# Flamingo block with mixture of experts: two groups of four PSUM banks, row-tile steps in neighbouring pairs

**Trace summary.** One profiled execution on the slowest core, in us unless ns is written; L12 is line 12 of the kernel. 1 busy time (PEld: TensorE's weight loads), 2 busy tenths in 40 slices (PEclk: granted clock), 3 DMA queues, 4 the chain that ended last, 5 costly groups with the idle time before them and its releaser, 6 DMA issues.

```text
span 1143.9 us, 35984 instructions
## 1 busy us (share of the span) xinstructions
PE 1098.1 (96%) x12925; PEld 835.1 (73%) x12926; DVE 822.3 (72%) x2359; ACT 706.0 (62%) x1242; POOL 266.3 (23%) x372
## 2 busy tenths in 40 slices
PE   7999999999999999999999999999949999999976
PEld 4676767777777677777677777767728999999965
DVE  6656577777777777777777688888875666666646
ACT  4676777777777777777777777776633343343313
POOL 1001212222222222222211320314331222222224
PEclk9999999999999999999999999999978999999989
DMA  5032302331111111111110210111215322222237
GB/s 163 27 108 72 91 6 86 98 93 40 53 46 40 49 40 53 36 36 39 41 31 26 71 40 20 31 35 40 67 36 174 94 72 70 70 74 66 68 138 272
DMA packets 53550, 77.35 MB, mean 68 GB/s; under 512 B 10560, under 2 KB 37568, under 8 KB 53280
## 3 DMA queue, kind: packets, MB, share of 16 engines
q1 hardware_dynamic: 43392, 52.39, 15.7%
q0 software_dynamic: 6096, 15.66, 4.1%
q10 hardware_dynamic: 3920, 7.34, 1.9%
HBM read 51.32 MB, written 24.05 MB: 66 GB/s over the span
## 4 chain that ended last, share of the span: by engine, by line
PE 88%; issue 5%; DMA 2%; POOL 2%; DVE 2%; ACT 0%; SPq 0%; ACTq 0%; DVEq 0%; POOLq 0%
PE bank L1295 14%; PE quad L1305 11%; PE bank L1495 10%; PE quad L1507 10%; PE quad L1317 8%; PE bank L1395 7%; PE sums L1328 6%; PE bank L1442 4%; PE quad L1314 3%; PE bank L1288 3%; PE bank L1431 3%; PE bank L1463 2%; PE bank L1328 2%; PE bank L1412 1%; DMA join_in<-kept_dram 1%
## 5 line engine op out<-in xcount | busy, mean ns | idle before, releaser
L774 ACT ACTIVATE probs<-quad 125x1792 f32<-125x1792 f32 (+1 forms) x128 | 213.2, 1665 | 101.9 <-PE quad L1317 101.2
L1044 DVE TENSOR_REDUCE row_max_A<-quad 112x2 f32<-112x750 f32 x128 | 120.4, 940 | 95.2 <-PE quad L1305 93.8
L852 ACT ACTIVATE scored_half<-quad 112x750 bf16<-112x750 f32 (+1 forms) x160 | 131.5, 822 | 43.5 <-PE quad L1305 43.3
L881 ACT ACTIVATE tile_w<-hidden_w 128x1024 f32 x63 | 66.6, 1057 | 98.2 <-PE bank L1495 91.8
L1495 PE MATMUL bank<-tile_inT,tile_w 128*128 128x128 f32 x1008 | 124.8, 278 | 0.0
L1046 DVE TENSOR_REDUCE row_max_A<-scored_half 112x2 f32<-112x750 bf16 x128 | 118.9, 929 | 4.9 <-ACT scored_half L852 4.1
L1495 PEld LDWEIGHTS bank<-tile_inT,tile_w 128*128 128x128 f32 x1008 | 119.7, 195 | 0.1
L1507 PE MATMUL quad<-output_w,hiddenT 128*128 x504 | 119.4, 380 | 0.1
L1305 PE MATMUL quad<-kT_A,qT_A 32*112 32x375 f32 x1024 | 115.2, 519 | 0.3 <-DVE row_max_A L1044 0.2
L1234 DVE TENSOR_SCALAR hiddenT<-bank,hidden_b 128x128 f32<-128x128 f32 x252 | 71.1, 344 | 51.7 <-PE bank L1495 49.7
L735 POOL DMA_INDIRECT kept_dram<-tile_out,take_back x63 | 61.0, 968 | 185.5 <-DVE tile_out L1255 180.4
(11 more groups left out here) (239 smaller groups left out, 1998.1 us busy)
## 6 DMA issues: line engine op xcount, KB each, us to landing
ctxT<-in_ctxT_dram SPq DMA_DIRECT2D x32, 375.0 KB, 3.4
tile_in<-sent_dram SPq DMA_DIRECT2D x63, 129.0 KB, 2.1
join_in<-kept_dram SPq DMA_DIRECT2D x14, 512.0 KB, 5.7
hidden_w<-in_hidden_w_dram SPq DMA_DIRECT2D x8, 512.0 KB, 4.6
output_w<-in_output_w_dram SPq DMA_DIRECT2D x8, 512.0 KB, 4.8
x_in<-in_x_dram SPq DMA_DIRECT2D x32, 112.0 KB, 2.3
x_res<-in_x_dram SPq DMA_DIRECT2D x32, 112.0 KB, 2.1
x_dram<-x_shift SPq DMA_DIRECT2D x32, 112.0 KB, 3.3
```

Of the source, the lines that this page charges most:

```text
L774: act.activation(probs[0:rows, t.buffer("probs", step), :, :], quad[0:rows, :, 0:U * T], ACT.Exp, scale=SCALE).then_inc(taken[kind_of(step ...
L852: act.activation(scored_half[:, t.buffer("half", step), 0:RT // 2 * n].rearrange("t (r s) -> t r s", s=n), quad[0:T, RT // 2:RT, 0:n], ACT ...
L1044: dve.tensor_reduce(row_max["A"][:, i:P // 2:ROWS], quad[0:T, 0:RT // 2, 0:S], AX_X, ALU.max).then_inc(taken[kind], 1)
```

**Old kernel.**

- time, median of 3 runs: 1144.48 us
- runs: 1144.48, 1144.37, 3758.41 us
- span of the profiled execution: 1143.9 us
- PE / PEld / DVE / ACT busy: 1098.1 / 835.1 / 822.3 / 706.0 us

**Task.**

```python
def _L0_xattn_ref(q, k, v, Wq, bq, Wk, bk, Wv, bv, Wo, bo):
    qh = _heads(q @ Wq.T + bq)
    kh = _heads(k @ Wk.T + bk)
    vh = _heads(v @ Wv.T + bv)
    scores = jnp.einsum('bhqd,bhkd->bhqk', qh, kh) / np.sqrt(HD).astype(np.float32)
    probs = jax.nn.softmax(scores, axis=-1)
    out = jnp.einsum('bhqk,bhkd->bhqd', probs, vh)
    ...
    return out @ Wo.T + bo
...
attn_out = _attention(src, Wq, bq, Wk, bk, Wv, bv, Wo, bo)
x = _ln(src + attn_out, ln1_g, ln1_b)
ff = _moe(x, gW, gb, W1, b1, W2, b2)
return _ln(x + ff, ln2_g, ln2_b)
...
x = x + jnp.tanh(g_xattn[0]) * _L0_xattn_ref(_layernorm(x, axis=-1), ctx_1024, ctx_1024, ...)
x = x + jnp.tanh(g_ffn[0]) * _L0_ffn_ref(_layernorm(x, axis=-1), ...)
```

**Patch.**

**Banks.** `quad`, the three banks and `sums` are replaced by two equal groups, `quad0` and `quad1`, of four banks each. A new function `places()` walks the order once and says where each step writes. One group is the working group of the N and C steps, which rotate over its four banks, beginning with the third. An R step takes the other group. If a second R step follows with no N or C step between, it takes the working group, and the first step's group becomes the working group of what follows. `bank_free` waits for the reader of everything that stood in the banks to be written, bank by bank.

**Maxima.** The 4 x 375 columns of an item's maxima go into three fills of 500 columns (`PIECES`: 375+125, 250+250, 125+375) in place of four of 375. Each fill is reduced in pieces of 125 into `part_max`; a further small reduction (semaphore `folded`) makes the row maxima from 12 pieces. ScalarE's copy of two banks becomes two copies of one bank each, for `M.max` and `X.max`, each with its own count in `copied`, so that a bank comes free alone.

**Weighted values.** `B.pv0` to `B.pv2` become one step `B.pv` after all three `B.s`; it writes a bank of the working group like any other.

**Order.** `FIRST`, `ORDER` and `LAST` are written anew; the body has turns 14 to 24. A stage's wait for its weights, which stood at the first step of an item's stage F or C, stands at the steps that read them. The two constants `bxv_columns` and `bsv_columns` lie in `hidden_w`, whose load waits for `W.fold` too. The expert stage and the join use the same number of banks, taken out of the two groups.

Counted over the whole attention stage: R steps, 288 before and 256 now; runs of neighbouring R steps on TensorE, 288 before (each a single one) and 146 now (110 pairs, 36 single ones). Boundaries between N and C steps: 21 before, 33 now. TensorE steps after the last `B.pv`: 40 before, 51 now (4 and 5 `E.oN`, 2 and 4 `X.max`, 2 and 3 `C.v` among them).

TensorE, a stretch of one turn before, `A.v0`, `M.max0`, `A.xT`, `A.v1`, `X.max`, `B.pv2`, `D.pv`, `B.s0`, `E.rank`: `kT_A,qT_A` is `M.max`, `kT_C,qT_C` is `X.max`, the rows with `maxT_A` and the next are one `B.s`, `probs` rows are `B.pv` and `D.pv`.

```diff
+    def places(self):
+
+        banks, freed, holds, work, at, behind = {}, {}, {}, 0, 0, None
+        for use in self.program:
+            kind = kind_of(use[1])
+            if kind in QUADS:
+                quad = 1 - work
+                if behind is not None:
+                    quad, work, at = 1 - behind, behind, 0
+                mine, behind = [(quad, i) for i in range(RT)], quad
+            elif kind in BANKS:
+                mine, behind = [(work, (at + RT // 2) % RT)], None
+                at += 1
+            else:
+                continue
+            banks[use] = mine
+            freed[use] = [(holds[k], k[1]) for k in mine if k in holds]
+            for k in mine:
+                holds[k] = use
+        return banks, freed
...
-ORDER = [
-    "A.k0", "N.load+2", "N.ctx+2", "E.send-4", "M.max1-1", "F.aT-1", "A.k1", "M.max2-1", "E.copy-3", "E.aT-2",
...
+ORDER = """
+    A.v0-2 A.k0-1 X.max-2 C.bias-3 B.s2-2 F.oN-2 M.mT-2 A.k1-1 A.v1-2 E.aT-3 F.res-2 X.mT-2 F.aT-2 E.send-6 M.max0-1
+    D.s-2 E.copy-5 B.pv-2 E.pick-5 F.load-1 E.norm-4 M.max1-1 B.s0-1 E.oN-2 C.yT-2 C.v-3 N.load+2 F.out-2 E.rank-5
+    A.q C.qk0-2 C.qk1-2 E.gate-4 E.out-3 M.max2-1 F.shift-4 N.ln+1 B.s1-1 N.ctx-1 F.norm-2 D.pv-2 A.xT+1""".split()
...
-        banks = [ctx.enter_context(nc.psum_tensor(f"bank{i}", [P, BANK], F32)) for i in range(3)]
-        quad = ctx.enter_context(nc.psum_tensor("quad", [P, RT, BANK], F32))
-
-        sums = ctx.enter_context(nc.psum_tensor("sums", [P, BANK], F32))
+        quads = [ctx.enter_context(nc.psum_tensor(f"quad{i}", [P, RT, BANK], F32)) for i in range(2)]
...
+        def bank_free(pe, t, step):
+
+            counts = {}
+            for (b, s), i in ATTENTION.freed.get((t.base, step), []):
+                kind, n = kind_of(s), Turn(ATTENTION, b).count(s)
+                by = taken
+                if kind in copied and i >= RT // 2:
+                    by, n = copied, copies(n, i)
+                counts[by[kind]] = max(counts.get(by[kind], 0), n)
+            for by, n in counts.items():
+                pe.wait_ge(by, n)
...
-                        n = S if s == "M" else U * T
-                        act.activation(scored_half[:, t.buffer("half", step), 0:RT // 2 * n].rearrange("t (r s) -> t r s", s=n),
-                                       quad[0:T, RT // 2:RT, 0:n], ACT.Copy).then_inc(copied[kind], 1)
+                        n = KEYS if s == "M" else U * T
+                        for i in range(RT // 2):
+                            act.activation(scored_half[:, t.buffer("half", step), i * n:(i + 1) * n], bank[0:T, RT // 2 + i, 0:n],
+                                           ACT.Copy).then_inc(copied[kind], 1)
...
+                        dve.tensor_reduce(part_max[:, 0:RT // 2, f:f + RT], bank[0:T, 0:RT // 2, 0:KEYS].rearrange("t r (j s) -> t r j s", s=SC),
+                                          AX_X, ALU.max).then_inc(taken[kind], 1)
...
+                            dve.tensor_reduce(row_max["A"][:, :].rearrange("t (r w) -> t r w", w=ROWS)[:, :, 0:U],
+                                              part_max[:, :, :].rearrange("t r (u j) -> t r u j", j=NSC), AX_X, ALU.max).then_inc(folded, 1)
...
-                        maxima(t, "M", index_of(step)).then_inc(made[kind], 1)
+                        at = 0
+                        for u, first, last in PIECES[index_of(step)]:
+                            mm = maxima(t, "M", bank, u, first, last, at)
+                            at += last - first
+                        mm.then_inc(made[kind], 1)
...
-                        of = step.replace(".pv", ".s")
-                        pe.wait_ge(taken["B.s"], t.count(of))
+                        pe.wait_ge(taken["B.s"], t.item("B", NSC, NSC))
                         pe.wait_ge(taken["A.v"], t.item("B", 2, 2))
-                        if index_of(step) == 0 and t.later("B", 1):
-                            pe.wait_ge(taken["B.pv"], t.item("B"))
-                        weigh(t, of, "A", SC, sums).then_inc(made[kind], 1)
+                        weigh(t, [f"B.s{j}" for j in range(NSC)], "A", SC, bank).then_inc(made[kind], 1)
```

More of the change, by code:

```diff
@@ L112, in __init__ @@
             self.starts.setdefault(use[1][0], use)
+        self.banks, self.freed = self.places()
         self.uses = {}
@@ L236 @@
-BEGIN, END = 10, 24
+QUADS = {"M.max", "X.max", "B.s", "D.s"}
+BANKS = {"A.k", "A.v", "A.xT", "A.q", "M.mT", "B.pv", "F.oN", "F.aT", "F.out", "C.yT", "C.qk", "C.v",
+         "X.mT", "W.gate", "W.fold", "E.oN", "E.aT", "E.out", "E.rank", "D.pv"}
+KEYS = RT * SC
+PIECES = [[(u, max(0, f * KEYS - u * S), min(S, (f + 1) * KEYS - u * S)) for u in range(U)
+           if u * S < (f + 1) * KEYS and (u + 1) * S > f * KEYS] for f in range(U * S // KEYS)]
+ORDER = """
+    A.v0-2 A.k0-1 X.max-2 C.bias-3 B.s2-2 F.oN-2 M.mT-2 A.k1-1 A.v1-2 E.aT-3 F.res-2 X.mT-2 F.aT-2 E.send-6 M.max0-1
+    D.s-2 E.copy-5 B.pv-2 E.pick-5 F.load-1 E.norm-4 M.max1-1 B.s0-1 E.oN-2 C.yT-2 C.v-3 N.load+2 F.out-2 E.rank-5
+    A.q C.qk0-2 C.qk1-2 E.gate-4 E.out-3 M.max2-1 F.shift-4 N.ln+1 B.s1-1 N.ctx-1 F.norm-2 D.pv-2 A.xT+1""".split()
@@ L240 @@
     ORDER,
-    {"bank": (3, {"A.k", "A.v", "A.xT", "A.q", "M.mT", "F.oN", "F.aT", "F.out", "C.yT", "C.qk", "C.v",
-                  "X.mT", "W.gate", "W.fold", "E.oN", "E.aT", "E.out", "E.rank", "D.pv"}),
-     "quad": (1, {"M.max", "X.max", "B.s", "D.s"}),
-     "probs": (PROBS, {"B.s", "D.s"}),
+    {"probs": (PROBS, {"B.s", "D.s"}),
      "half": (2, {"M.max", "X.max"})}, BEGIN, END, FIRST, LAST, "SWL")
@@ L481, in bank_of, with copies @@
         def bank_of(t, step):
-            return banks[t.buffer("bank", step)] if kind_of(step) in ATTENTION.pools["bank"][1] else None
-        def buffer_free(eng, t, pool, step, by):
-            last = t.before(pool, step)
-            if last is not None:
-                eng.wait_ge(by[kind_of(last[1])], last[0].count(last[1]))
-                if pool == "quad" and kind_of(last[1]) in copied:
-                    eng.wait_ge(copied[kind_of(last[1])], last[0].count(last[1]))
+            places = ATTENTION.banks.get((t.base, step))
+            if places is None:
+                return None
+            return quads[places[0][0]] if kind_of(step) in QUADS else quads[places[0][0]][:, places[0][1], :]
+        def copies(n, i=RT - 1):
+            return (n - 1) * (RT // 2) + i - RT // 2 + 1
+        def bank_free(pe, t, step):
[8 more added lines that the diff above has]
+                pe.wait_ge(by, n)
         def settled(eng, passed):
@@ L562, in move @@
                         sp.dma_start(x_res[:, k, :], io["x"][bass.ds(n * T, T), :]).then_inc(res_loaded[k], DMA)
[L563 removed]
+                    elif step == "B.pv" and t.item("B") == NB - 1:
                         keys_over(sp)
@@ L771, in exps @@
                 if last is not None:
-                    pv = last[1].replace(".s", ".pv") if last[1][0] == "B" else "D.pv"
-                    act.wait_ge(made[kind_of(pv)], last[0].count(pv))
-                act.activation(probs[0:rows, t.buffer("probs", step), :, :], quad[0:rows, :, 0:U * T], ACT.Exp,
+                    pv = last[1][0] + ".pv"
+                    act.wait_ge(made[pv], last[0].count(pv))
+                act.activation(probs[0:rows, t.buffer("probs", step), :, :], bank_of(t, step)[0:rows, :, 0:U * T], ACT.Exp,
                                scale=SCALE).then_inc(taken[kind_of(step)], 1)
@@ L1336, in turn @@
                     k, bank = t.slot(s), bank_of(t, step)
-                    for pool in ("bank", "quad"):
-                        if kind in ATTENTION.pools[pool][1]:
-                            buffer_free(pe, t, pool, step, taken)
-                    if t.item(s) == 0 and s in "FC":
+                    bank_free(pe, t, step)
+                    if t.item(s) == 0 and kind in ("F.out", "C.qk", "C.v"):
                         weights(pe, "B" if s == "F" else "C")
```

174 lines of the change are left out of this document (91 added, 83 removed), and 3 rows, old and new, of the table ORDER.

**Estimate beforehand.** TensorE was taken to bound the attention stage. Work saved, 33 + 9.7 - 1.2 = 41.5 us, less 4.5 for waits and 5 for the tail, gives 32 us: 1144.4 - 32 = 1112 us, range 1098 to 1131.

**Effect.** Faster: a run takes 2.4% less time than it did.

The changed kernel takes 1116.64 us (median of 4 runs, 1114.30 to 1121.18) against 1145.66 us for the kernel before on the same chip (median of 4; one of them, 3758.41, is far off). The ratio is 0.9755, 95% interval 0.9729 to 0.9782: faster by 2.4%. In two further sets the ratio was 0.9724 (0.9696 to 0.9753) and 0.9735 (0.9716 to 0.9753). The forecast was 1112 us, 2.8% less. The profiled execution took 1114.3 us, the least of the four; its span is 1111.8 us, so against 1143.9 the span is 32.1 us shorter.

A forecast was written before the change was run, and what follows sets the result against it.

The forecast's parts named there:

- The turn: Attention stage, from one `X.max` to the next: near 24.1 us in place of 25.45.
- visits: Each entry of TensorE into row-tile steps and exit costs 0.35 us beside its columns; nine a turn.
- waits: TensorE held by ScalarE or DVE in the attention stage: 0.15 us a turn, 4 to 5 us in all.
- the tail: Last `B.pv` to first expert tile: 51 steps in place of 40, 5 us lost, between 0 and 7.
- Joining: 110 pairs of row-tile steps on TensorE, each saving 0.35 less 0.05 us: 33 us.
- the seam: Boundary between two neighbouring row-tile steps: taken as 0.05 us, bounds 0.01 and 0.35.
- the 0.19: Time of `M.max` beyond its columns, for filling and emptying the array: 0.19 us, paid once.
- Rival 2: Second step of a pair loads only after the first ends: 0.19 us a pair, 15 us back, 1127; chance 0.13.
- The dropped fills: Fourth `M.max` gone: 32 x 0.35 = 11.2 us saved, less 1.5 for more rounds, net 9.7 us.
- the tightest place: Pair `M.max2`, `B.s1`: ScalarE's reads of `A.q` end so that `B.s1` comes some 0.05 us late.
- rival 3: ScalarE or DVE behind at the pairs: `B.s1` waits 0.5 us a turn, 13 us more, 1125; chance 0.14.
- Rival 4: Slower: a pair waits for banks whose reader queues behind a 1.66 us exponential; 50 us, 1162; chance 0.06.

The follow-up runs named there:

- experiment 7: Changed kernel with gate weights later, expert loads one by one, or both: 1118.98 us (unchanged 1116.02), 1112.51 and 1114.20 us (unchanged 1115.12).
- experiment 2: Kernel before with only the maxima in three fills of 500 columns, old banks kept: 1156.85 us, ratio 1.0093.
- experiment 6: Changed kernel with four fills of 375 columns in the two groups, the fourth at either of two places: 1161.06 and 1155.61 us.
- Experiment 4: Changed kernel with ScalarE's copy of two banks as one instruction again, both coming free together: 1135.68 us, ratio 0.9926.

**Why the prediction was right, by its own steps.**

**The turn.** 25.45 less 1.5 plus 0.15 made 24.1; it is 24.11 to 24.13. The time and the mechanism, visits saved by pairs, came as foretold; that the number came so near is in part luck, as the terms below show.

**The sum.** Forecast: 41.5 us less work of TensorE, 4 to 5 lost in waits, 5 in the tail, 32 in all. The span: 38.3 less busy time, 3.7 more idle up to the last `B.pv`, 2.75 more in the tail, less 0.2 elsewhere: 32.1. The agreement of the sums is luck: the work was put 3.2 us too high, and the tail, the waits and the rest together as much too high as losses. The profiled run is the fastest of its four, too. By medians the gain is 29.0 us, and the median came out 4.6 us above the forecast, because the other runs' spans are longer than the profiled one (1113.8, 1119.4 and 1115.9). What made them longer is not on record, since they have no trace; experiment 7 shows in other profiles what can do it, stalls on issue and the clock, neither of which the prediction had.

**Joining** was right in kind and, in the change's own pairs, in size. `M.max2` with `B.s1` takes 1.99 us (518.54 to 520.53); alone the fill takes 1.05 and `B.s1` 1.09 (486.98 to 488.07, experiment 2). That is 0.15 less inside the pair, foretold 0.14 (0.19 for one fill and emptying, less 0.05 for the seam); with an entry and an exit 0.31, foretold 0.30. `X.max` with `B.s2` takes 1.94, as 0.98 and 1.10 less 0.14 make. So for these fills the 0.19 belongs to the visit and not to each step; that it belongs to each step was the sign by which the prediction would have been wrong. With the short fills of experiment 6 the sign shows in part: their pair is 0.04 shorter than the lone steps (0.80 and 1.08 for 0.83 and 1.09). A visit alone costs 0.376 (0.35 foretold), and a seam in the bare stretch nothing. Rival 2 is out.

**The dropped fills** are the term that was sized on a wrong ground. Their 9.7 us were counted as visits alone, as if free of the banks and of the length of the other fills. In the old banks they bring -11.5 us; in the new ones 0.8 us a turn. And read from the same table the other way, joining and two groups with four fills left bring 0.5 us a turn (25.47 to 24.95), where the prediction had four pairs at 0.30 less 0.15 of waits, 1.05. The two parts are worth 0.5 and -0.3 alone and 1.34 together: the gain belongs to fills and groups together, and a sum that adds parts can't show that. It came out right because the change has both.

**`M.max2` to `B.s1`** was said to be 0.65 to 0.72 and is 0.93, and `X.max` to `B.s2` 0.83 and is 0.87. The first was a slip: the figure was worked out with the 750 columns of before. It also went into the tightest place, where `B.s1` was due at 4.30 us after the start of `A.q` and ScalarE ready at 4.25 and 0.1 for the release. Measured, `A.q` starts at 514.81 and `B.s1` at 519.47, 4.66 later, and ScalarE's last read ends at 4.51:

```profile
518.68 0.64 ACT L801 ACTIVATE kT_C<-quad,columns 128x112 f32<-128x112 f32 x2
```

**The waits.** 3.7 us in all is near the 4 to 5 foretold, but at another place: the ten turns have no idle time, and all of it lies in the start and the end of the stage. The reckoning that put `B.s1` some 0.05 us late took the copies at their length and left out which bank comes free first. Experiment 4 shows what hung on it: 19 us, rival 3's mechanism at another place (rival 3 was priced at 13). The change was spared it by two lines that the prediction costed at 0.2 us a turn of ScalarE's time and no more.

**The tail** is 7.9 us longer, foretold near 5, but costs 2.75 us of idle time, foretold 5: the longer tail is in part the work that stood ahead of it before. A longer stretch isn't a loss of its length.

**Rival 4**, a pair held by an exponential, does not show in the change: no wait of TensorE's matmuls on `probs` stands in its table of waits. A step held by one is real elsewhere: with the pairs parted, `probs` holds TensorE for 10.1 us, and a fourth fill at the wrong place waited 0.55 on it.

**What to carry to other kernels.**

Steps that use the same tiling of TensorE should stand beside each other, in pairs at least: a visit costs its fixed price once, and joining saves it, but how much depends on what stands in the pair (0.15 us inside with the long fills here, 0.04 with the short ones). But such a pair claims many banks at once, so give them back one by one and let the next step take the one that is read first; price the drain of a larger fill, not only the instructions that it saves. And measure a part alone before adding it to a sum, since a part can be worth nothing without its partner.
